# Two attention stages: the first loads in another order, and one wait moved to the first score

## What was changed

In both attentions the first loads are issued in another order: all those of the max pass first (Q chunk 0, K blocks 7 down to 0, Q chunks 1 and 2), then all those of the scores in the same order. Number and size of the loads are the same. TensorE's wait for the rows of ones, which GpSimd sets, moves from ahead of the first tile to ahead of the first score.

```diff
-                    for b in range(NCH):
-                        load_k(MAX_AT, k_max_in, 0, b)
-                        if b < QSLOTS:
-                            load_q(MAX_AT, q_max_in, b)
-                        load_k(SCORE_AT, k_score_in, 0, b)
-                        if b < QSLOTS:
-                            load_q(SCORE_AT, q_score_in, b)
+                    for half, k_arrived, q_arrived in ((MAX_AT, k_max_in, q_max_in), (SCORE_AT, k_score_in, q_score_in)):
+                        load_q(half, q_arrived, 0)
+                        for b in range(NCH - 1, -1, -1):
+                            load_k(half, k_arrived, 0, b)
+                        for n in range(1, QSLOTS):
+                            load_q(half, q_arrived, n)
                     load_k(MAX_AT, k_max_in, 1, 0)
                     load_k(SCORE_AT, k_score_in, 1, 0)
...
                         if h == 0:
+                            if u == 0:
+                                pe.wait_ge(ones_set, 1)
                             if b == 0:
...
-                    pe.wait_ge(ones_set, 1)
                     pe.wait_ge(o_clear, 1)
```

## What the kernel has to compute

```python
x = x + ga * attn1(layernorm(x) * (1 + ca) + sa)        # causal, 16 heads of 16, rope
h = layernorm(x) * (1 + cb) + sb
h = h + attn2(rmsnorm(h, g1))                           # causal, 16 query heads on 4 key heads
x = x + gb * (h + moe(rmsnorm(h, g2)))                  # 4 experts, top 2
# in each attention:
scores = where(causal, q @ k.T / sqrt(16), -inf)
out = softmax(scores) @ v @ wo
```

## Where the time went without the edit

| | |
|---|---|
| median time | 4501.37 us |
| profiled execution, its time | 4499.94 us |
| profiled execution, its span | 4498.2 us |
| TensorE busy (matmul) | 4220.4 us, 94% |
| VectorE busy | 3279.0 us, 73% |
| ScalarE busy | 2635.1 us, 59% |
| max-pass matmuls (L805), both attentions | 1710.4 us busy, 128.5 us idle before them, 112.6 us of it until a load of K |
| granted TensorE clock, mean | 0.945 of full speed |

### Profiler output for the unedited kernel

One profiled execution on the slowest core, in us unless ns is written; L12 is line 12 of the kernel. 1 busy time (PEld: TensorE's weight loads), 2 busy tenths in 40 slices (PEclk: granted clock), 3 DMA queues, 4 the chain that ended last, 5 costly groups with the idle time before them and its releaser, 6 DMA issues. The chain is left out here.

```text
span 4498.2 us, 89199 instructions
## 1 busy us (share of the span) xinstructions
PE 4220.4 (94%) x34414; PEld 2211.9 (49%) x34414; DVE 3279.0 (73%) x6854; ACT 2635.1 (59%) x3058; POOL 470.8 (10%) x352
## 2 busy tenths in 40 slices
PE   6579999999999999678999999999999979999999
PEld 4433333333333333554333333333333478888887
DVE  6568999999999991568999999999998042222233
ACT  2206777778777877220777777877777633333322
POOL 4400000000000000350000000000000013333332
PEclk8858999999999999785999999999999979999999
DMA  4541121122111000541001111111000010000001
GB/s 149 141 54 30 26 41 30 23 54 44 30 40 26 12 16 12 172 131 30 19 19 27 22 27 22 21 26 25 15 16 16 26 46 11 13 10 14 15 28 42
DMA packets 113936, 170.87 MB, mean 38 GB/s; under 512 B 17713, under 2 KB 53425, under 8 KB 113586
## 3 DMA queue, kind: packets, MB, share of 16 engines
q1 hardware_dynamic: 113586, 166.02, 15.9%
HBM read 125.06 MB, written 39.85 MB: 37 GB/s over the span
## 5 line engine op out<-in xcount | busy, mean ns | idle before, releaser
L720 ACT ACTIVATE att_prob<-att_sT 128x1024 f32<-128x1024 f32 (+3 forms) x2304 | 2198.1, 954 | 920.9 <-PE att_sT L823 492.5
L746 DVE TENSOR_REDUCE att_part_max<-att_s_max 128x1 f32<-128x512 f32 x3584 | 2200.3, 686 | 52.7 <-PE att_s_max L805 42.3
L805 PE MATMUL att_s_max<-att_K,att_Q 48*128 48x512 f32 (+3 forms) x4608 | 1710.4, 452 | 128.5 <-DMA att_K<-k_dram 112.6
L818 PE MATMUL att_sT<-att_Q,att_K 50*128 50x512 f32 (+3 forms) x4608 | 1645.5, 432 | 0.0
L839 PE MATMUL att_o_acc<-att_prob,tok_b 128*17 128x256 f32 (+1 forms) x17408 | 1340.0, 380 | 1.1 <-ACT att_prob L720 1.1
L805 PEld LDWEIGHTS att_s_max<-att_K,att_Q 48*128 48x128 f32 x4608 | 734.8, 192 | 1018.7 <-DVE att_part_max L746 607.2
L818 PEld LDWEIGHTS att_sT<-att_Q,att_K 50*128 50x128 f32 x4608 | 693.9, 185 | 122.3 <-issue 105.7
L839 PEld LDWEIGHTS att_o_acc<-att_prob,tok_b 128*17 128x17 f32 x17408 | 289.1, 95 | 683.4 <-issue 333.7
L743 DVE CUSTOM_DVE_ANT_0 att_masked_s<-att_s_max,mask_q 128x128 f32<-128x128 f32 (+3 forms) x1024 | 448.3, 487 | 171.9 <-PE att_s_max L805 153.1
L1225 DVE TENSOR_TENSOR moe_h<-moe_gated,moe_ps 128x512 f32<-128x512 f32 x192 | 132.2, 689 | 571.6 <-ACT moe_gated L1188 570.7
L905 POOL COPY out_As<-tok_a 128x1024 f32 x16 | 16.5, 1042 | 3188.3 <-PEq L962 3156.5
(11 more groups left out here) (134 smaller groups left out, 2816.6 us busy)
## 6 DMA issues: line engine op xcount, KB each, us to landing
att_Q<-q_dram SPq DMA_DIRECT2D x384, 128.0 KB, 3.9
att_K<-k_dram SPq DMA_DIRECT2D x192, 128.0 KB, 4.1
q_dram<-qkv_parts SPq DMA_DIRECT2D x32, 512.0 KB, 3.2
k_dram<-qkv_parts SPq DMA_DIRECT2D x16, 512.0 KB, 2.8
moe_raw<-w_all SPq DMA_DIRECT2D x24, 288.0 KB, 2.8
att_K<-k_dram SPq DMA_DIRECT2D x192, 32.0 KB, 1.9
qkv_xb<-x SPq DMA_DIRECT2D x8, 512.0 KB, 4.2
qkv_cos<-rope SPq DMA_DIRECT2D x8, 512.0 KB, 4.7
```

The costliest lines, as they stand in the source:

```text
L720: nc.scalar.activation(prob[:, u % 2, 2 * p:2 * p + 2, off:CHUNK], sT[p][:, :, off:CHUNK], ACT.Exp, scale=DH ** -0.5).then_inc(exp_done, 1)
L746: nc.vector.reduce_max(part_max[:, n % 2, h, j, b:b + 1], bank[i % BANKS][:, 0:w], AX.X).then_inc(item_taken, 1)
L805: nc.tensor.matmul(out[:, 0:w], Q[MAX_ROWS, n % QSLOTS, h, j * P:(j + 1) * P], K[MAX_ROWS, slot, kh(h), 0:w], start=True, stop=True).then_ ...
L818: mm = nc.tensor.matmul(sT[p][:, h % 2, off:CHUNK], K[SCORE_ROWS, slot, kh(h), at:at + P], Q[SCORE_ROWS, n % QSLOTS, h, off:CHUNK], start= ...
```

## On the chip

The kernel now needs 1.7% less time.

The changed kernel takes 4422.74 us, the median of 4 runs (4419.58 to 4426.65), against 4498.9 us in the runs beside them: a ratio of 0.9832, with a 95% interval of 0.9815 to 0.9849. It is 76 us faster; the spans of the two profiled executions differ by 77.9 us (4498.2 and 4420.3).

A forecast was written before the change was run, and what follows sets the result against it. The prediction took each attention's start to be bound by loads. Savings of about 58 us in the first and 24 in the second sum to 82: 4501 - 82 = 4419 us; it predicted 4418 us, range 4400 to 4434.

The forecast's parts named there:

- 66.9 us become about 9, a gain of 58: First attention's start: six loads (6.4 us) plus 2.5 us latency replace 63 loads before the first tile, removing about 58 us.
- 24 us in the second attention: Second attention's start: of 38.7 us idle, 32 remain after the block change; six loads take about 8, so 24 go.
- nothing is given back in the max pass: Max pass: three loads take 3.2 us per 16 tiles, VectorE 9.65, so loads stay ahead; first score at about 94 us.
- sum of 82 us: Whole kernel: about 58 us from the first attention's start and 24 from the second's, 4501 to 4419 us.
- possible bonus: First scores: a little more gain if the clock, 0.50 there, rises earlier after a shorter pause; no size given.
- the other side: Clock rise near 360 comes some 200 us of work later; TensorE loses about 100 us, kernel about 4520; slower: 0.02.

## Review

### Why the prediction was right

The forecast was 4418 us, within 4400 to 4434; measured were 4422.74 us, 76 us less than the 4498.9 us beside it. The forecast's gain was 83 us, from a base of 4501; that the base came out 2 us lower hides part of the 7 us by which the gain was too large, and is luck.

**The main cause is the number of loads ahead of the first max tile.** The first chunk begins with K block 7, and the old order issued blocks 0 to 7, so its tile waited for 63 loads, 66.9 us in the first attention, while the matmuls and row maxima of the attention stood still. With 6 loads it waited 8.8 us. In four kernels that differ in the order of the first loads, from the queue's start to the first tile (from their timelines; the first has the old order, the third both the new direction and the halves apart):

| first loads | loads up to block 7's max half | first attention, us | second, us | whole kernel, us |
|---|---|---|---|---|
| blocks 0 to 7, halves together | 63 | 66.9 | 31.2 | 4498.9 |
| blocks 0 to 7, halves apart | 33 | 37.1 | 18.4 | 4459.24 |
| blocks 7 to 0, halves apart | 6 | 8.8 | 6.8 | 4422.74 |
| blocks 7 to 0, halves together | 6 | 8.8 | 7.1 | 4423.72 |

The second and fourth whole times are from another set of runs, in which the kernel before took 4501.3 us. The first-attention times lie on a line of about 1.0 us for each load of 128 KB ((66.9 - 8.8) / 57 = 1.02; the kernel with 33 is 0.8 us off it). In the second attention a load costs 0.43 us ((31.2 - 6.8) / 57): there the loads of K are 32 KB. Whether that price is set by their bytes or by the queue's pace (three loads issued in 1.35 us), no run here separates. The Trainium skill says, in "DMA: Bandwidth & Descriptors", section "Queues, rings and completion order", that on each DMA engine descriptors are consumed in ring order, though a later one may finish its write first. The trace agrees with the order: with blocks 7 to 0 and the halves together, the tiles of blocks 6, 5 and 4, whose last loads are number 15, 27 and 39, could start 18.2, 30.8 and 42.5 us after the queue began.

**The step "66.9 us become about 9, a gain of 58" was right:** 8.76 us, a gain of 58.2. Of the 9 us, 2.5 were latency, for which the prediction showed no row; six loads at 1.02 us leave 2.6 of the 8.76. **The step "24 us in the second attention" was right:** 31.23 us became 6.75, a gain of 24.5, where the prediction had 32 and 8.

**The step that nothing is given back in the max pass was right.** From the first tile to the first score both kernels take 85.8 us, though after the change the DMA share is 1.08 or 1.09 in the first 60 us of it, and before it was 0.85 in the first 10 and at most 0.05 in the next 60. The first score comes 94.5 us after the queue began, against the 94 of the prediction, and the loads end about 73 us after, against its 75 (DMA share 0.45 in the 10 us from 260.4 on). The tiles ahead of the first score were miscounted: the traces show 152 in both kernels, 128 of the first chunk and 24 more, not 144; some of them are narrow, and the time was as foreseen.

**The sum of 82 us was somewhat too large: the profiles differ by 77.9, the medians by 76.** The two starts gave 82.7 us. The remaining 4.8 us, by landmarks of the two profiled executions: the first attention's queue began 0.7 us later, the score stage of the first attention took 1.6 us longer and that of the second 0.8, and the stretches behind each attention 1.0 and 0.7. The first three are no larger than what two executions of the changed kernel differ by (the queue began at 191.63 and at 189.89, the first score stage took 1450.8 and 1449.1 us); why the last two differ is open. The prediction saw a possible bonus from a clock that rises earlier after a shorter pause. That did not come here: in the changed kernel's first attention the clock went from 0.50 to 1.00 (1.2 to 2.4 GHz) about 24 us after the first score, before the change 20 us after. Nor did the other side come, a rise some 200 us later.

No effect of the change on this lag is shown: it differs as much between executions of one kernel, and the changed kernel profiled a second time had 20 us in place of 24. With only the wait for the ones moved, the old order of loads kept, these were the windows in the first attention (first score at 339.3) and in the second (2123.0). The columns are the stretch, its length, the busy time of TensorE, of its weight loads, of VectorE, ScalarE and GpSimd, then the granted clock, the DMA share and GB/s:

```profile
339.30:349.30 10.00, 10.00 (x54) 4.58 (x53) 6.22 (x20) 3.58 (x6) 0.00 (x0) 0.50 0.13 30
349.30:359.30 10.00, 10.00 (x82) 3.45 (x84) 7.63 (x13) 6.17 (x7) 0.00 (x0) 0.73 0.23 52
359.30:369.30 10.00, 10.00 (x104) 3.49 (x96) 10.00 (x17) 8.45 (x9) 0.00 (x0) 1.00 0.01 2
...
2142.00:2152.00 10.00, 10.00 (x60) 3.22 (x60) 6.07 (x10) 5.12 (x5) 0.00 (x0) 0.50 0.00 0
2152.00:2162.00 10.00, 10.00 (x96) 3.21 (x92) 9.19 (x15) 7.49 (x8) 0.00 (x0) 0.93 0.01 2
```

The first rise comes about 15 us after the first score, the second about 30, in one execution. The score stage, from its first score to the last transposed output, took 1447.3 us in the first and 1454.0 in the second. In all eight profiled executions, those of all kernels here, it goes with the lag: 1447.3 to 1447.5 us at 15, 1448.6 at 18, 1449.1 to 1449.4 at 20, 1450.2 and 1450.4 at 22, 1450.8 to 1451.1 at 24, 1452.0 at 26, 1454.0 at 30. That is about 0.44 us for each us at the lower clock ((1454.0 - 1447.3) / (30.4 - 15.2)), and enough for differences of some us between two runs of one kernel.

**The parts of the change are not worth the same.** The direction of the blocks alone, all else as before, gave 4431.31 us against 4421.82 for the changed kernel and 4498.99 for the kernel before beside it: 68 of 77 us. There the first tile waited for the fill of the ones, 15.45 us of GpSimd, until 15.5 us after the queue began. Moving that wait does nothing while the loads hold the first tile for 64 to 67 us (4501.34 against 4501.3 us, ratio 1.0), and is worth 6.7 us at the first tile once they come in 8.8. Interleaving the halves again, with the wait moved, costs 7.9 us of waits for blocks 6, 5 and 4. The two do not add up: undone together they cost 6.8 us up to the first score, and no load holds a tile, since the tile that starts late finds its next blocks there.

In whole kernels the wait, undone alone, showed only 2.3 us over the 4422.74 us of another set of runs, and the halves 1.0, less than the runs scatter. The profiled executions show more, once two things are taken out of their spans that differ between executions of one kernel as well: the time before the first attention's queue begins (189.07 to 191.76 us) and the two score stages. What is left is longer than in the changed kernel by 6.0 us with the wait undone, by 8.3 with the halves interleaved, by 8.5 with both undone (against the changed kernel profiled beside it) and by 80.9 in the kernel before; the changed kernel's own two executions differ by 1.2. With one or two executions of each, these sizes are rough, but they are near the 6.8, 7.8 and 6.8 us by which the first score of the first attention comes later: the two parts do count in the whole time, and do not add up there either.

### What to carry to other kernels

Before a stage, list the first loads in the order in which the first consumer waits for them, and count those that stand ahead of the one that it wants first: with the DMA engines full, each cost its whole transfer time here, about 1.0 us for 128 KB. The gain is kept when what follows consumes more slowly than the queue delivers (here 9.65 us of tiles against three loads, about 3 us); with other loads mixed in, some of it is lost (7.9 us here, with 12 loads, about 12 us, from one block to the next). A wait that is hidden behind a longer one cost nothing here until the longer one was gone (0 us, then 6.7 at the first tile); look for it in the same change.

### What was not expected of the hardware

During the max tiles ahead of the first score, 85.8 us in which the profile shows TensorE busy nearly throughout, the granted clock stayed at 0.50 (1.2 GHz), in both attentions of all eight profiled executions; it rose only after the scores had begun, 15 to 30 us after the first one, and the lag differed within one execution. The Trainium skill says in "TensorE: Matmul & The Clock Gate", section "What's actually happening", that the throttled state is the default and activity releases it. The rows agree so far that the clock rose after work had begun, but it did not rise during these max tiles. Why, and why the lag varies, no run here shows. It cost little: at 0.50 the full max tiles came every 0.60 us, with VectorE busy 10.00 us in each window of 10.

A DMA share of 1.09 and 132 GB/s beside the max tiles did not slow them: 18 tiles fell into 10 us with it, and as many with a share of 0.05.
